# Another order for the four quarter transfers of a turned block

## The edit

The loop over the four quarters takes them in the order 0, 2, 1, 3. The transfers themselves, their sizes, their number, the semaphore and all waits are as they were.

```diff
 QUAD = 32
 QUADS = 128 // QUAD
+QUADS_IN_TURN = (0, 2, 1, 3)
...
                     run = QUARTER // QUADS if step in QUARTERED else BANK
-                    for q in range(QUADS):
+                    for q in QUADS_IN_TURN:
                         sp.dma_start(Pt[slot][:, q * run:(q + 1) * run],
                                      Pq[n % Q_SLOTS][q * QUAD:(q + 1) * QUAD, 0:QUADS * run].rearrange(
                                          "r (b n) -> r b n", b=QUADS)).then_inc(turned[slot], 16)
```

## The program it belongs to

```python
x = x + _L0_conv_ref(_gn(x), ...)
x = x + _L1_conv_ref(_gn(x), L1_conv_W)
x = x + _L2_conv_ref(_gn(x), L2_conv_W)
x = x + _L3_conv_ref(_gn(x), ...)

# L1 and L2, for each image of hw = 4096 pixels
t = jnp.einsum('bhwc,cd->bhwd', x, W).reshape(B, hw, C)
xn = xf * inv_norm
sim = jnp.einsum('bic,bjc->bij', xn, xn)
sim = jnp.power(jax.nn.relu(sim), GAMMA)
y = jnp.einsum('bij,bjc->bic', sim, t)
```

## Baseline

| | before |
|---|---|
| time, median of 3 runs | 423.71 us (421.93 to 429.65) |
| the profiled execution's own time | 424.23 us |
| its span on the slowest core (core 5) | 422.4 us |
| spans of the eight cores | 417.9 to 422.4 us |
| TensorE (PE) busy | 405.8 us, 96% |
| VectorE (DVE) busy | 362.2 us, 86% |
| ScalarE (ACT) busy | 293.6 us, 70% |
| the DMA queue: 42,016 packets, 66.76 MB | 66.2% of the span of 16 engines |

### Profiler output for the unedited kernel

One profiled execution on the slowest core, in us unless ns is written; L12 is line 12 of the kernel. 1 busy time (PEld: TensorE's weight loads), 2 busy tenths in 40 slices (PEclk: granted clock), 3 DMA queues, 4 the chain that ended last, 5 costly groups with the idle time before them and its releaser, 6 DMA issues.

```text
span 422.4 us, 6879 instructions; the slowest of 8 cores (417.9 to 422.4 us)
## 1 busy us (share of the span) xinstructions
PE 405.8 (96%) x2752; PEld 215.6 (51%) x2752; DVE 362.2 (86%) x304; ACT 293.6 (70%) x274; POOL 25.3 (6%) x35
## 2 busy tenths in 40 slices
PE   8999999889999999999899899989999999999996
PEld 8577444334555545455357444334545545455474
DVE  2676996779999999889977996889999999999776
ACT  1416999677668976689316999677668976689324
POOL 4200350000000000000000250000000000000000
PEclk9999999999999999999999999999999999999999
DMA  7500277899983889858820177888885898858801
GB/s 207 157 1 2 51 171 161 191 205 236 210 226 91 183 217 215 223 120 192 228 65 2 45 170 166 194 238 208 217 216 119 198 225 227 214 135 190 223 1 26
DMA packets 42048, 67.20 MB, mean 159 GB/s; under 512 B 5344, under 2 KB 11808, under 8 KB 42016
## 3 DMA queue, kind: packets, MB, share of 16 engines
q1 hardware_dynamic: 42016, 66.76, 66.2%
HBM read 3.83 MB, written 0.26 MB: 10 GB/s over the span
## 4 chain that ended last, share of the span: by engine, by line
PE 61%; SPq 16%; DVE 9%; DMA 7%; issue 4%; ACT 2%; DVEq 0%
PE PS L1113 19%; PE PS L1133 18%; PE PS L1071 17%; SPq L445 12%; DMA turned_P<-Pq 4%; DMA turned_P<-in_strips_dram 3%; SPq L456 2%; DVE Pq L775 2%; DVE P L788 2%; PE PS L915 2%; DVE X L796 2%; PE PS L992 2%; SPq L454 1%; PE PS L1189 1%; PE PS L1147 1%
## 5 line engine op out<-in xcount | busy, mean ns | idle before, releaser
L775 DVE STREAM_TRANSPOSE Pq<-P 128x2048 f32<-128x2048 f32 (+1 forms) x64 | 236.5, 3737 | 25.0 <-DMA turned_P<-Pq 18.9
L569 ACT ACTIVATE R<-PS 128x1024 f32<-128x1024 f32 (+1 forms) x144 | 137.0, 995 | 61.9 <-PE PS L1071 61.9
L1113 PE MATMUL PS<-P,TW 128*64 128x512 f32 (+1 forms) x560 | 130.3, 580 | 0.0
L579 ACT ACTIVATE P<-R 128x2048 f32<-128x2048 f32 (+1 forms) x68 | 126.7, 1863 | 2.2
L1071 PE MATMUL PS<-XS 128*64 128x512 f16 (+1 forms) x576 | 114.0, 374 | 3.5 <-ACT R L569 3.1
L1133 PE MATMUL PS<-turned_P,TW 128*64 128x512 f32 (+1 forms) x464 | 108.7, 580 | 6.4 <-DMA turned_P<-Pq 5.8
L1071 PE MATMUL PS<-XR,XS 128*64 128x512 f16 (+1 forms) x576 | 114.7, 373 | 0.0
L1113 PEld LDWEIGHTS PS<-P,TW 128*64 128x64 f32 x560 | 46.8, 137 | 65.9 <-issue 63.5
L796 DVE SCALAR_TENSOR_TENSOR X<-PS,y_unscale,X 64x512 f32<-64x512 f32 (+1 forms) x84 | 60.8, 724 | 7.3 <-PE PS L1133 2.5
L1133 PEld LDWEIGHTS PS<-turned_P,TW 128*64 128x64 f32 x464 | 37.5, 137 | 47.5 <-issue 30.9
L1071 PEld LDWEIGHTS PS<-XS 128*64 128x64 f16 x576 | 39.6, 110 | 39.1 <-issue 15.6
(11 more groups left out here) (107 smaller groups left out, 150.1 us busy)
## 6 DMA issues: line engine op xcount, KB each, us to landing
turned_P<-Pq SPq DMA_DIRECT2D x224, 256.0 KB, 4.6
turned_P<-Pq SPq DMA_DIRECT2D x32, 64.0 KB, 2.2
turned_P<-in_strips_dram SPq DMA_DIRECT2D x3, 512.0 KB, 10.6
XR<-XS SPq DMA_DIRECT2D x20, 64.0 KB, 2.0
X<-in_x_dram SPq DMA_DIRECT2D x4, 256.0 KB, 4.2
turned_P<-in_strips_dram SPq DMA_DIRECT2D x1, 640.0 KB, 8.6
XS<-XR SPq DMA_DIRECT2D x8, 64.0 KB, 3.8
out_dram<-X SPq DMA_DIRECT2D x4, 64.0 KB, 2.0
```

The source lines that it names most:

```text
L569: nc.scalar.activation(tiles_of(Rr[at % R_SLOTS], step, e), PS[:, bank:bank + 2, 0:cols].rearrange("p z (c n) -> p z c n", n=HALF_BANK), A ...
L579: nc.scalar.activation(Pp[at % P_SLOTS][:, cols], Rr[at % R_SLOTS][:, cols], ACT.Square).then_inc(sq_done, 1)
L775: nc.vector.transpose(Pq[n % Q_SLOTS][:, 0:squares].rearrange("p (b j k r) -> p k j b r", b=QUADS, j=tiles, k=tiles), Pp[at % P_SLOTS][:, ...
L1113: ins = mm(sums.rearrange("p (c n) -> p c n", n=HALF_BANK), TW[:, half, tile, :], tiles_of(Pp[at % P_SLOTS], step, jj // HALF_TILES)[:, jj ...
```

## Forecast, written ahead of the run

TensorE bounds the kernel, transfers only in each layer's first column. Two stretches lose 2.3 and 1.4 us, 3.7 us; about half returns: 423.7 - 2 = 421.7 us, range 416 to 425.5 us.

## Timing with the edit

Run time went down by 1.5%.

With the order 0, 2, 1, 3 the kernel takes 416.07 us (median; 415.36 to 416.19), against 422.82 us (421.54 to 429.65) for the kernel before on the same chip. The ratio is 0.9847, with a 95% interval of 0.9822 to 0.9871, so the kernel is 1.5% faster, clear of the noise but under 2%. By the medians that is 6.75 us less, by the ratio 6.5 us.

What follows compares the result with a forecast made beforehand.

Steps and rivals of the forecast that it cites:

- partition halves: SBUF reads: the skill's partitions 0 to 63 use eight of the 16 ports, 64 to 127 the other eight; no row shows it.
- about half: First column of each layer: share of TensorE's 3.7 us loss expected back, taken as 2 us off 423.7 us.
- two stretches: First column of each layer, 70 to 90 and 256 to 276 us: TensorE loses 2.3 and 1.4 us.
- named wait for transfers: Whole kernel: what TensorE waits for transfers, 5.8 us, the first part of the most that could be gained.
- ceiling of 8.9 us: Whole kernel: most that could be gained, TensorE's 5.8 us wait for transfers plus 3.1 us for ScalarE.
- second wait: Whole kernel: TensorE's wait for ScalarE, 3.1 us, said to follow from its wait for transfers.
- stall at the shared destination: First columns and layers' ends: blocks land 0.2 us later, TensorE waits some 3 us more, 427 us; slower by over 2%: 0.04.

## Looking back

### Why the prediction was right in its direction and short in its size

**What bounds the kernel: right but for one wait.** The prediction put TensorE as the bound, and the transfers as the limit only in the first column of each layer. With the new order in the first two columns of blocks alone, 13 of the 32 turned blocks of a layer, the kernel took 416.8 us, against 416.07 us with it everywhere and 422.8 us before. TensorE also waited for a transfer at the end of the first layer on some cores (1.26 us on the core that the prediction read), which the prediction did not count.

**The mechanism: right, as far as it was stated.** The prediction supposed, with an if, that neighbours in the queue hinder each other when they read neighbouring groups of partitions, and cited partition halves beside it. The main cause of the gain of 6.75 us is this: two transfers next to each other in the DMA queue are slow when both read from partitions 0 to 63, or both from 64 to 127, and fast when one reads from each half. With nothing else running, 16 transfers of 256 KB took 24.45 us with sources in one half and 19.38 us with alternating halves, 172 against 217 GB/s. The old order 0, 1, 2, 3 puts two such pairs into each block. An order with both pairs within a block, but otherwise arranged (1, 0, 3, 2), gave back three quarters of the gain, at 420.74 us, and another alternating order (0, 3, 1, 2) kept it all, at 415.77 us. The wording "neighbouring groups" was loose: groups 1 and 2 are neighbours as well, and 16 transfers that alternate between them are as fast (19.54 us). The Trainium skill, "SBUF — State Buffer", section "Door 1: The DMA port swizzle", puts partitions 0 to 63 on eight ports and 64 to 127 on the other eight; the split between groups 1 and 2, the same in every trial here, agrees with that, though no trace shows a port. In its section "Can I just issue two DMAs to hit both halves?" the page gives two concurrent transfers, one on a tile at partition 0 and one at partition 64, 6% over a single one and says that they serialize. That is another comparison than the one here, where a queue of 16 transfers with alternating halves ran 26% faster than one with a single half (217 against 172 GB/s). Whether the halves matter in a filled queue is decided by this measurement.

**The size: the step that failed.** The sum took back "about half" of the 3.7 us of TensorE that two stretches lost, 2 us, and the gain measured 6.75 us. Three things were wrong in it.

- The loss was read from two stretches of 20 us. Counted from the first to the last direct sum, the core used for the prediction lost 5.2 us in the first layer and 2.7 us in the second, 7.9 us together, against the 161.7 and 161.8 us that its layers take after the change. The named wait for transfers, 5.8 us, was itself short of this. The stretches left out the waits from 58 to 70 us (0.35 us) and around 210 us (1.26 us on this core, 2.3 us on another). The latter vanished with the new order, and it was gone on this core even with the new order in the first two columns alone.
- "About half" treated the gain as if it grew with the DMA rate. TensorE takes a block every 5.16 us, and a few blocks are ready ahead, so it loses only what the queue falls behind beyond this lead. Before, the queue brought one every 6.5 us in the first column, and the lead ran out. At 5.8 to 6.2 us the queue is still slower than TensorE, but the lead lasts until the stretch is over, and then the whole loss comes back. It is not all or nothing: with the order 1, 0, 3, 2 the DMA rate from 50 to 100 us rose to 199 GB/s (mean of the cores) and not to 207, from 192 before, and a quarter of the gain came. With the order 0, 2, 3, 1, which reached 208 GB/s there, the kernel took 416.0 us, although over the whole run its packets gained less than half as much (271 us of each DMA engine instead of 280, where the change has 257). What counts is the rate in the first columns.
- The ceiling of 8.9 us, the 5.8 us that TensorE waited for transfers and 3.1 us that it waited for ScalarE, held by luck. The prediction said that the second wait follows from the first; it is 3.1 us after the change too, and does not depend on the transfers. Without it the ceiling would have been 5.8 us, below the 6.75 us that came.

**The other side: it did not come.** The prediction's way to a slower kernel was a stall at the shared destination. No stall showed: with the same sources and the destination columns swapped, 16 transfers took 24.45 us, as they did unswapped.

**The range and the chances.** The time, 416.07 us, lay inside the range of 416 to 425.5 us by 0.07 us only. That was luck: the gain was three times the forecast one. The change stayed within 2%, as forecast.

### What to carry to other kernels

When one queue carries transfers that each read only a part of the partitions, alternate those from partitions 0 to 63 with those from 64 to 127; it costs nothing. Where several were waiting in line, it was worth a fourth of the rate here against one half alone (19.4 against 24.4 us for 16 transfers), and a tenth of the time against the ascending order (19.6 against 21.8 us). Count every transfer of the queue as a neighbour, also those between the blocks. Judge what a faster side engine brings by the time that the bounding engine loses from the first to the last piece of its work, not by a busy share of chosen stretches or a named wait alone. Where work is buffered ahead, the bounding engine loses only what the side engine falls behind beyond the buffer, so a small gain of the side engine can remove the whole loss. Once it is gone, only the side engine's own rows can still tell two versions apart, and they must be read in the stretch where it was late, not over the whole run.

### What the runs showed of the hardware

- Two transfers in a row from two different groups of one half are as slow as the same group twice: 24.45 us for 0 1 0 1 and 24.37 us for 0 0 0 0, against 19.38 us for 0 2 0 2.
- The gain showed only with more than one block in the queue. A single block of four took 7.15 us in the old order and 7.05 us in the new one, where four blocks took 21.62 and 19.51 us.
- In the slow groups the DMA engines show a higher busy share (0.88) at a lower rate (172 GB/s) than in the fast ones (0.78, 217 GB/s): so the packets' time grew though no more data moved, and a high share alone did not say that the engines were at their limit.
- With two moves that read partitions 64 to 127 behind each block, the order 0, 2, 3, 1 came within 0.25 us of full alternation (25.28 and 25.03 us), as a count of same-half neighbours that includes the moves gives it. Without moves it took 20.76 us, between 19.51 and 21.62 us, and faster than seven same-half neighbours in place of eight would make it. The order 1, 0, 3, 2 ran 0.4% faster in the kernel than 0, 1, 2, 3, though not in the trials alone. What sets these last two differences stays open.
